# Attention with V stationary: the result comes out turned and is multiplied by turned reciprocals of the sums; expert groups masked by one minimum

**Trace summary.** One profiled execution on the slowest core, in us unless ns is written; L12 is line 12 of the kernel. 1 busy time (PEld: TensorE's weight loads), 2 busy tenths in 40 slices (PEclk: granted clock), 3 DMA queues, 4 the chain that ended last, 5 costly groups with the idle time before them and its releaser, 6 DMA issues.

```text
span 419.2 us, 8881 instructions
## 1 busy us (share of the span) xinstructions
PE 342.3 (82%) x2356; PEld 293.3 (70%) x2356; DVE 276.6 (66%) x906; ACT 184.1 (44%) x621; POOL 169.7 (40%) x197
## 2 busy tenths in 40 slices
PE   3889999999999989998997878988889878885000
PEld 3687988888888787777777866877777767773000
DVE  4745597877969778976733655666565655564297
ACT  2383765756667446252222434454434444452000
POOL 3701104363524534682421545555555545545000
PEclk9997999999999999996996989999999999999555
DMA  7992518466504612132231545544454545542699
GB/s 238 337 362 109 164 70 292 146 241 192 204 31 135 265 56 72 48 125 77 90 113 49 147 125 166 146 150 143 152 157 136 158 141 168 153 129 76 251 412 354
DMA packets 34277, 68.95 MB, mean 164 GB/s; under 512 B 5323, under 2 KB 25836, under 8 KB 33356
## 3 DMA queue, kind: packets, MB, share of 16 engines
q1 hardware_dynamic: 27292, 47.54, 35.8%
q0 software_dynamic: 6960, 21.11, 13.6%
HBM read 39.87 MB, written 28.77 MB: 164 GB/s over the span
## 4 chain that ended last, share of the span: by engine, by line
PE 47%; DVE 20%; issue 10%; ACT 7%; DVEq 5%; DMA 5%; another core or an unknown queue 3%; SPq 1%; ACTq 1%; POOL 0%; POOLq 0%
PE psS L1105 13%; PE psF L905 5%; PE psG L1114 4%; PE psF L87 3%; DVEq L117 3%; PE psS L1096 3%; PE psS L87 3%; PE psF L1114 3%; DMA hs_ctx<-in_ctxT 3%; DVE nmax L1169 2%; PE psF L1004 2%; DVE w L1565 2%; PE psG L939 1%; DVE w L1567 1%
## 5 line engine op out<-in xcount | busy, mean ns | idle before, releaser
L609 POOL DMA_INDIRECT shares<-xn2T_all,e_number x81 | 83.7, 1034 | 92.4 <-DVE xn2T_all L1553 76.0
L568 POOL DMA_INDIRECT dispatch<-work,slot_now x64 | 62.6, 979 | 95.8 <-issue 46.2
L1105 PE MATMUL psS<-work,arena 128*128 128x128 f32 x648 | 88.8, 281 | 2.8 <-DVE arena L1548 2.8
L1105 PEld LDWEIGHTS psS<-work,arena 128*128 128x128 f32 x648 | 81.4, 197 | 4.1 <-DVE arena L1548 3.6
L1542 DVE SCALAR_TENSOR_TENSOR work<-psS,b,work 128x128 f32<-128x128 f32 x81 | 28.3, 349 | 62.3 <-issue 33.9
L806 ACT ACTIVATE work<-psS 128x256 f32<-128x256 f32 x81 | 30.9, 383 | 58.4 <-issue 31.8
L1548 DVE COPY arena<-w 128x768 f32 x81 | 44.5, 551 | 5.2 <-PE psG L1114 2.8
L817 ACT ACTIVATE work<-psS,b 128x128 f32<-128x128 f32 x81 | 29.6, 366 | 37.0 <-PE psS L1105 35.0
L1114 PE MATMUL psG<-arena,work 128*128 128x256 f32 x80 | 26.5, 413 | 16.1 <-DVE work L1542 10.4
L1096 PE MATMUL psS<-ident,xn2T_all 128*128 128x128 f32 x162 | 32.1, 281 | 2.3 <-issue 1.3
L905 PE MATMUL psF<-arena 128*128 128x64 f32 x256 | 32.7, 284 | 1.3 <-ACT arena L682 1.3
(11 more groups left out here) (213 smaller groups left out, 747.0 us busy)
## 6 DMA issues: line engine op xcount, KB each, us to landing
xn2T_all<-dispatch SPq DMA_DIRECT2D x81, 160.0 KB
w<-in_w SPq DMA_DIRECT2D x6, 1536.0 KB, 8.3
w<-shares SPq DMA_DIRECT2D x7, 1024.0 KB, 11.1
dispatch<-padding SPq DMA_DIRECT2D x8, 640.0 KB
w<-in_w SPq DMA_DIRECT2D x1, 2304.0 KB, 8.0
out<-x SPq DMA_DIRECT2D x7, 256.0 KB, 10.1
hs_ctx<-in_ctxT SPq DMA_DIRECT2D x8, 192.0 KB, 3.8
x<-in_x SPq DMA_DIRECT2D x1, 1536.0 KB, 10.1
```

The lines of the kernel that those rows point to most:

```text
L568: pool.indirect_dma_start(dispatch, bass.IndirectOffsetOnAxis(ap=slot_now[:, par, j * TOPK + k:j * TOPK + k + 1], axis=0), xn2[:, par, j, ...
L609: pool.indirect_dma_start(shares, bass.IndirectOffsetOnAxis(ap=e_number[:, u:u + 1], axis=0), e_y[:, u, :], None).then_inc(added[u], 16)
L1105: ins = pe.matmul(psS[:, 2 + u % 2, m * P:(m + 1) * P], e_w13[:, u % 3, k, m * INTER:(m + 1) * INTER], e_xT[:, u % 3, k, :], start=(k == 0 ...
```

**Old kernel.**

- median of 3 runs: 419.13 us (415.83 to 421.17)
- the profiled execution: its own time: 420.95 us
- the profiled execution: its span: 419.2 us, mean granted TensorE clock 0.935
- busy over the span: PE 342.3 us, DVE 276.6, ACT 184.1, POOL 169.7
- busy in 80 to 120 us (attention): PE 37.91 of 40 us, DVE 31.52, ACT 26.80, clock 1.00
- busy in 280 to 320 us (experts): PE 34.20 of 40 us, DVE 24.47, ACT 17.60, clock 1.00
- busy in 380 to 419 us (end): PE 4.10 of 39 us, DVE 24.64, DMA share 0.75

**Task.**

```python
# x [8,256,256] f32, ctx_768 [8,256,192]
x = x + xattn(layernorm(x), ctx_768)        # q = qn @ Wq.T, k, v = kv @ Wk.T, kv @ Wv.T; 4 heads of 64
                                            # softmax(q k^T / 8) @ v, then @ Wo.T + bo
x = x + ffn(layernorm(x))

# ffn, xf = [2048, 256]:
scores = softmax(xf @ gw + gb)                                    # 32 experts
group_scores = sum(top_k(scores as [T, 8, 4], 2))                 # 8 groups of 4
keep the 4 best groups; masked = where(keep, scores, -inf)
indices = top_k(masked, 4); weights = scores at the indices
y = sum over the chosen experts of w_e * (silu(xf@w1+b1) * (xf@w3+b3) @ w2 + b2)
z = silu(xf @ sw1 + sb1) * (xf @ sw3 + sb3) @ sw2 + sb2           # shared expert
return y + z
```

**Modification.** V's slice of a head (128 x 64) becomes the stationary operand and the turned probabilities of both tiles (256 columns) the moving one. The result of two heads lands turned in the two halves of the partitions of one bank. The reciprocals of the sums are spread to 64 columns a head by ACT (`widen`), turned by PE (`shares_T`), copied out by ACT (`turned_out`), and one DVE multiplication of 128x512 (`attend_take`) writes `attT`, which the projection reads. The transposes of the attention result and ACT's copy of them are gone. The group mask is one tensor-tensor minimum with `bound = 7 - 2 * rank` in place of a multiplication and an addition. On DVE `route_groups` now stands between the two `maxima`, `route_keep` in the following `norm2`, and `attend_sums` ahead of it. The scatters of POOL are paced by other semaphores.

```diff
-        att = part(TPB, D)
-        attT = part(TPB, KD, P)
+        wide = part(TPB, HEADS, HD)
+        turned = arena[:, at[0] - TPB * D:at[0]]
+        attT = part(KD, LQ)
...
-        keep = sb("keep", [P, TPB, GROUPS])
-        keep1 = sb("keep1", [P, TPB, GROUPS])
+        bound = sb("bound", [P, TPB, GROUPS])
...
-        def attT_bank(b):
-
-            return psF[:, 2, :] if isinstance(b, int) and b == BATCHES - 1 else psF[:, 0, :]
+        def shares_bank(b):
+
+            return psF[:, 2 if isinstance(b, int) and b == BATCHES - 1 else 0, :]
...
-                    last_one = isinstance(b, int) and b == BATCHES - 1
-                    scatter(b - 2, par, (("att_psum", TPB * (b + 1)),
-                                         ("proj_psum", TPB * b + 1) if last_one else ("scores_psum", TPB * (b + 2)),
-                                         ("proj_psum", TPB * (b + 1) if last_one else TPB * b + 1)))
+                    last_two = isinstance(b, int) and b >= BATCHES - 2
+                    last_one = last_two and b == BATCHES - 1
+                    scatter(b - 2, par, (("attT_psum", b + 1) if last_one else ("scores_psum", TPB * (b + 2)),
+                                         ("proj_psum", TPB * b + 1 if last_two else TPB * (b + 1)),
+                                         ("proj_psum", TPB * (b + 1)) if last_two else ("q_psum", b + 3)))
...
+                        h = (hp % 2) * 2 + hp // 2
                         ins = act.activation(probs[:, j, hp, :], psS[:, 2 * j + hp // 2, (hp % 2) * LQ:(hp % 2 + 1) * LQ], ACT.Exp,
-                                             bias=nmax[:, j, hp:hp + 1], accum_out=psums[:, j, hp:hp + 1])
+                                             bias=nmax[:, j, hp:hp + 1], accum_out=psums[:, j, h:h + 1])
...
-            def attend_out(b):
-                act.wait_ge(s["attT_psum"], b + 1)
-                act.activation(attT, attT_bank(b).rearrange("p (t k q) -> p t k q", t=TPB, k=KD), ACT.Copy).then_inc(s["attT_ready"], 1)
+            def widen(b):
+
+                act.wait_ge(s["prcp_ready"], b + 1)
+                if not isinstance(b, int) or b >= 1:
+                    act.wait_ge(s["attT_ready"], b)
+                act.activation(wide, spread(prcp[:, :, :], 3, HD), ACT.Copy).then_inc(s["wide_ready"], 1)
+
+            def turned_out(b):
+
+                act.wait_ge(s["turned_psum"], b + 1)
+                act.activation(turned, shares_bank(b), ACT.Copy).then_inc(s["turned_ready"], 1)
...
+                widen(b)
                 probs_out(b, 0)
                 probs_out(b, 1)
+                turned_out(b)
...
-                attend_out(b)
...
-            def attend(b, j, par, front):
-                pe.wait_ge(s["pT_ready"], TPB * b + (j + 1))
+            def shares_T(b, front):
+
+                pe.wait_ge(s["wide_ready"], b + 1)
+                if front:
+                    pe.wait_ge(s["v_ready"], b + 2)
+                for k in range(KD):
+                    for j in range(TPB):
+                        ins = pe.transpose(shares_bank(b)[:, k * LQ + j * P:k * LQ + (j + 1) * P],
+                                     wide[:, j, 2 * k:2 * k + 2, :].rearrange("p h d -> p (h d)"), ident[:, :])
+                ins.then_inc(s["turned_psum"], 1)
+
+            def attend(b, par, front):
+
+                pe.wait_ge(s["pT_ready"], TPB * (b + 1))
                 pe.wait_ge(s["v_ready"], b + 1)
                 if front:
-                    pe.wait_ge(s["q_ready" if j == 0 else "k_ready"], b + 2)
-                elif j == 1:
+                    pe.wait_ge(s["k_ready"], b + 2)
+                else:
                     pe.wait_ge(s["x1_ready"], TPB * b)
-                for hp in range(HEADS):
-                    h = (hp % 2) * 2 + hp // 2
+                for k in range(KD):
+                    y = psF[:, 1, k * LQ:(k + 1) * LQ].rearrange("p (j q) -> p j q", j=TPB)
                     for t in range(2):
-                        ins = pe.matmul(psF[:, 2 - j, h * HD:(h + 1) * HD], pT[:, j, t, hp, :], v_sb[:, par, t, h * HD:(h + 1) * HD],
-                                        start=(t == 0), stop=(t == 1))
-                ins.then_inc(s["att_psum"], 1)
-
-            def attend_T(b, front):
-                for j in range(TPB):
-                    pe.wait_ge(s["att_ready"], TPB * b + (j + 1))
-                    if front and j == 0:
-                        pe.wait_ge(s["v_ready"], b + 2)
-                    for k in range(KD):
-                        ins = pe.transpose(attT_bank(b)[:, j * LQ + k * P:j * LQ + (k + 1) * P], att[:, j, k * P:(k + 1) * P], ident[:, :])
+                        for r in range(2):
+                            h, rows = 2 * k + r, slice(r * HD, (r + 1) * HD)
+                            ins = pe.matmul(y[rows], v_sb[:, par, t, h * HD:(h + 1) * HD], pT[:, :, t, 2 * r + k, :],
+                                            start=(t == 0), stop=(t == 1))
                 ins.then_inc(s["attT_psum"], 1)
...
-                        ins = pe.matmul(proj_bank(b, j), attT[:, j, k, :], wo[:, k, :], start=False, stop=(k == KD - 1))
+                        ins = pe.matmul(proj_bank(b, j), attT[:, k, j * P:(j + 1) * P], wo[:, k, :], start=False, stop=(k == KD - 1))
...
+                shares_T(b, front)
                 if tail:
                     norm2_T(b - 1, 1 - par)
-                attend(b, 0, par, front)
+                attend(b, par, front)
                 if tail:
                     gate(b - 1)
-                attend(b, 1, par, front)
-                if front:
-                    scores(b + 1, 0)
-                else:
-                    shared_up(1, 0)
-                attend_T(b, front)
-                if front:
-                    scores(b + 1, 1)
-                else:
-                    shared_up(1, 1)
+                for j in range(TPB):
+                    if front:
+                        scores(b + 1, j)
+                    else:
+                        shared_up(1, j)
...
-                st.did(dve.tensor_scalar(keep[:, :, :], grank[:, :, :], TOPG - 0.5, None, ALU.is_lt), "keep")
-                dve.tensor_scalar(keep1[:, :, :], grank[:, :, :], TOPG - 0.5, 1.0, ALU.is_lt, ALU.subtract).then_inc(s["groups_kept"], 1)
+                dve.tensor_scalar(bound[:, :, :], grank[:, :, :], -2.0, 2.0 * TOPG - 1.0, ALU.mult, ALU.add).then_inc(s["groups_kept"], 1)
 
 
 
             def route_mask(b):
+
                 dve.wait_ge(s["groups_kept"], b + 1)
-                st.did(dve.tensor_tensor(by_group(masked), by_group(score), spread(keep[:, :, :].rearrange("p t g -> p (t g)"), 2, GSIZE), ALU.mult), "kept")
-
-            def route_others(b):
-
-                st.need("kept")
-                dve.tensor_tensor(by_group(masked), by_group(masked), spread(keep1[:, :, :].rearrange("p t g -> p (t g)"), 2, GSIZE),
-                                  ALU.add).then_inc(s["masked_ready"], 1)
...
-                st.did(dve.reciprocal(prcp[:, :, :], psums[:, :, :]), "prcp")
-
-            def attend_take(b, j):
-                st.need("prcp")
-                dve.wait_ge(s["att_psum"], TPB * b + (j + 1))
-                dve.tensor_tensor(att[:, j, :].rearrange("p (h l d) -> p l h d", l=2, d=HD),
-                                  psF[:, 2 - j, 0:D].rearrange("p (h l d) -> p l h d", l=2, d=HD),
-                                  spread(prcp[:, j, :].rearrange("p (l h) -> p l h", l=2), 3, HD), ALU.mult).then_inc(s["att_ready"], 1)
+                dve.reciprocal(prcp[:, :, :], psums[:, :, :]).then_inc(s["prcp_ready"], 1)
+
+            def attend_take(b):
+                dve.wait_ge(s["attT_psum"], b + 1)
+                dve.wait_ge(s["turned_ready"], b + 1)
+                dve.tensor_tensor(attT, psF[:, 1, :].rearrange("p (k q) -> p k q", k=KD), turned.rearrange("p (k q) -> p k q", k=KD),
+                                  ALU.mult).then_inc(s["attT_ready"], 1)
...
-                if tail:
-                    route_mask(b - 1)
                 for j in range(TPB):
                     if j:
                         residual(b, j)
                     wait_apart(dve, s["x1_ready"], TPB * b + (j + 1))
                     dve.bn_stats(st2[:, j, :], rows_of(b, j)).then_inc(stats_ready[j], 1)
+                if attended:
+                    attend_sums(b + 1)
                 if tail:
-                    route_others(b - 1)
+                    route_keep(b - 1)
                 for j in range(TPB):
                     wait_apart(dve, stats_ready[j], nth)
                     ins = dve.bn_aggr(mv2[:, j, :], st2[:, j, :])
                 st.did(ins, "aggr")
                 if tail:
+                    route_mask(b - 1)
...
-                attend_sums(b)
-                attend_take(b, 0)
+                else:
+                    attend_sums(b)
+                attend_take(b)
                 if tail:
                     gate_logits(b - 1)
-                if tail:
```

(32 more changed lines are left out.)

**Predicted.** PE and DVE, both nearly full, bound the attention steps in a loop of 18.0 us. A period of 17.5 us saves 3 us over six steps, the last step perhaps 1 us more: 415.5 us, range 408.5 to 423.

**After the run.** Change in run time: +3.5%.

The changed kernel took 432.42 us as a median of 10 runs (431.34 to 435.31), against 419.01 us before (415.83 to 422.78): ratio 1.0348, 95% interval 1.0309 to 1.0387, slower. Its profiled execution took 432.42 us with a span of 430.6 us and a mean granted clock of 0.915; the one before had a span of 419.2 us and 0.935.

What follows compares the result with a forecast made beforehand.

Steps and rivals of the forecast that it cites:

- one loop of 18.0 us: Attention steps: PE (busy 37.91 of 40 us) and DVE both close to full, so only savings shortening their shared loop count.
- The price of the product: Attend on PE: 32 instructions, 2 x 1.73 us, become 16, about 2.2 us if column halves overlap, held likelier than not.
- the strongest danger: Column halves don't overlap: attend keeps 3.5 us ahead of the gate, period about 18.75 us, kernel 424 us; no chance given.
- The sum of a period: Attention step: 4 us plus about 13.5 us of DVE make 17.5 us, 0.5 less than before.
- the first term: Part of each attention period from the norm's transposes to the logits, put at 4 us.
- the second term: DVE's part of each attention period, put at about 13.5 us.
- the predicted gain of 0.5 us per step: Attention period falls from 18.0 to 17.5 us, saving 3 us over six steps.
- The last step: Last attention step: ACT's copy of the turned result, at 162.49 us, leaves the path, worth perhaps 1 us.

**Why the prediction was wrong.**

**The measured outcome and its main cause.** The kernel was forecast at 415.5 us and went from 419.01 to 432.42 us, because the change put the reciprocal of the softmax sums into VectorE's list ahead of the ranking of the groups. VectorE works through its list in order, the sums come from ScalarE's exponentials of the next batch, and these end late; so VectorE stood still for 1.19 us in a step, with the ranking, which could have run, behind it. With the routing late, TensorE waited about 2 us in one piece in each step, and behind most of these waits its clock fell. Moving that one instruction behind the ranking, with nothing else changed, gave 421.75 us, 10.7 us of the loss; a step went from 19.34 to 17.90 us (17.86 before the change) and the granted clock in the steps to 1.00. Making the exponentials come earlier, with VectorE's list as it was, cut VectorE's wait to 0.28 us and gave 424.05 us, but left TensorE's long wait and a step of 18.78 us.

**What bounds the steps.** The prediction held that TensorE and VectorE form one loop of 18.0 us in which both are nearly full. The runs fit that: with the reciprocal moved a step is back at 17.90 us, although TensorE is busy only 35.30 us of 40 instead of 37.91, so the work saved on TensorE alone shortened nothing.

**The price of the product.** It took the 32 instructions of the product, 3.5 us, to become 16 that overlap in the two column halves of the array, about 2.2 us. Right: they took 1.88 to 1.97 us at full clock. At that pace two of them take what one instruction of full width takes (8 of those in 1.89 us). (Without overlap the prediction put 3.5 us; at the pace that it names, 8 in 1.89 us, 16 come to 3.8.) The Trainium skill, "TensorEngine Tiling (Array Packing)", Key Properties, says that different tiles execute their weight loads and matmuls in parallel; the trace agrees, with 16 instructions of 128x64 stationary and 256 moving columns in 1.95 us. What was named as the strongest danger, that the halves would not overlap, did not happen.

**The step that failed.** The sum of a period was "4 us from the norm's transposes to the logits plus about 13.5 us of DVE". In the changed kernel the first term was 4.66 us (102.65 to 107.31 us), 4.0 us where the clock was full (95.87 to 99.87 us with the reciprocal moved), and the second about 14.9 us (107.31 to 122.22 us). The prediction added up VectorE's instructions as if nothing in the new order waited, and TensorE's as if its clock stayed full. The change also moves the reciprocal of the sums, and the prediction did not ask what that one waits for: all eight exponentials of the next batch, which start only when the norm of the batch behind it has gone through ScalarE, TensorE and ScalarE again. That norm stands behind the gate's exponentials, which the later gate had put off from 104.36 to 107.82 us in the step while the step itself had begun only 2 us later. The exponentials end at about 115.0 us; the statistics ahead of the reciprocal end at 113.88 us. The difference is the wait. Even with the reciprocal moved the second term was 13.9 us (99.87 to 113.74 us), not 13.5, so the predicted gain of 0.5 us per step would not have come.

**The larger part is the clock that fell with it.** While VectorE is late with the routing, TensorE waits for it in one piece, 2.07 us in the step shown. Behind that wait the granted clock was 0.63 for 4.6 us, and the product took 2.56 us instead of 1.88. The changed kernel itself shows what this is worth: five of its six steps ran at a mean clock of 0.91 and took 19.43 to 19.88 us, one ran at 1.00 and took 18.49 us, with the same 1.19 us wait of VectorE in it. From these rows one estimates 1.2 us for the clock in each of five steps, about 6 of the 8.9 us that the six steps lost; the late reciprocal at full clock costs about 0.6 us in a step (18.49 against 17.90). No run held the clock up with the reciprocal in its new place, so the split is an estimate; that both parts go when the one instruction moves is measured. The clock's part is no accident of one execution: the mean granted clock of the ten runs was 0.912 to 0.928 in the changed kernel and 0.933 to 0.943 with the reciprocal moved. What decides whether the clock falls isn't shown: in the changed kernel it fell behind waits of 1.72, 1.90, 1.95, 2.07 and 2.11 us and not behind another of 1.95, and with the ranking in its old place not behind one of 3.58 us.

**The last step.** The prediction expected 1 us back, as ScalarE's copy of the turned result leaves the path. The stretch from the last product to the experts' first load grew by 3.2 us instead, from 61.6 to 64.8. TensorE's idle time in it grew from 2.7 to 5.3 us, with a wait of 2.60 us for the routing of the batch before; the rest is a lower clock (0.88 against 0.94). With the group scores and the ranking back in their old places that wait was 1.43 us and the stretch 58.5 us; but with the ranking in its new place and only ScalarE's norm moved ahead of the gate's exponentials the wait was 2.58 us and the stretch 59.4. Those two had the clock at 0.97 and 0.98. So about 1 us belongs to the place of the ranking, and the other 5 us between these stretches and that of the changed kernel to the clock.

**What stays open.** With the reciprocal moved the kernel is 3.2 us above the one before (ratio 1.0097, interval 1.006 to 1.0133), though its steps take the same time and its first experts' load is 1.4 us earlier in the profile (214.6 against 216.0 us). The rest of the kernel, which the change doesn't touch, took 205.7 us there and 203.2 us before; in the profiles of the changed kernel and of its variants it took 204.7 to 207.0 us. What makes that difference wasn't found. Reciprocal moved and ranking in its old place at once wasn't tried, nor was the one minimum of the mask alone, nor the new pacing of the scatters. Both moves together, the reciprocal behind the ranking and the norm ahead of the gate's exponentials, gave 429.71 us in four widely scattered runs, and why isn't known.

**What to carry to other kernels.**

When a change moves an instruction within an in-order list, ask first what it waits for and when that comes, and then what stands behind it; one short instruction (0.20 us here) whose input comes late costs the whole list its wait, and a sum of durations doesn't show it. Put the instruction that waits for the latest input behind all work that is ready. Look too at how the waits of the engine that is nearly full are cut: with the reciprocal moved, TensorE's 11.7 us of waits between 60 and 150 us came in pieces of up to 0.9 us and one of 1.70, with full clock (17.90 us a step); with ScalarE's norm moved instead, 10.9 us came mostly in four pieces of 2.2 to 3.1 us, with the clock at 0.93 to 0.96 (18.78 us a step). This is a hint and no rule, as a single wait of 3.58 us in another order left the clock full. And before a difference in one stretch is put down to a wait, compare the engine's idle time there and its clock: a stretch of 64.8 us and one of 59.4 had nearly the same idle time.

**What the runs showed of the hardware.**

Two column halves of TensorE run float32 matmuls side by side: 16 instructions of 256 moving columns in 1.88 to 1.97 us, 0.12 us each, where 8 of full width take 1.89 us.

Behind a single wait of TensorE for VectorE the granted clock fell in most steps of the changed kernel, but not in all: over the 4.6 us behind waits of 1.90 to 2.11 us it was 0.63 to 0.64 four times and 1.00 once. With the ranking in its old place the waits of the steps were up to 1.4 us, and one behind them 3.58 us, and it stayed at 1.00 from 40 to 160 us.

A small VectorE instruction can take over 4 us beside GpSimd. On VectorE and GpSimd of the changed kernel:

```profile
174.70 4.20 DVE L1261 TENSOR_SCALAR bound<-grank 128x16 f32<-128x16 f32 x1
...
175.15 3.72 POOL L521 TENSOR_TENSOR xn_low<-xn2T_all,xn_high 128x512 fp32r<-128x512 f32 x3
```

The same instruction takes 0.17 us in the steps, and it ended at 178.90 us, when GpSimd's three subtractions ended at 178.87. The kernel before has the same wait, on another instruction:

```profile
169.41 4.26 DVE L1160 SCALAR_TENSOR_TENSOR rstd<-rstd,rsq 128x2 f32<-128x2 f32 x1
```

with the subtractions from 169.93 to 173.65 us. The Trainium skill, "GPSIMD Engine Reference", Specifications, says that GpSimd's SBUF interfaces are shared with VectorE, with contention for instructions in a two-port mode or with two SBUF inputs. The times are compatible with that; no run here took the subtractions away. As both kernels have such an instruction of about 4.2 us, it is unlikely to be part of the difference.
